# Work reordered from the end of attention to the router, and two of four input batches scaled on ScalarE

### What is the reference?

```python
def _chunk_decompose(x):           # chunks of 64 rows
    ch_bias = (max(xp) + min(xp)) / 2          # per chunk and channel
    xz = xp - ch_bias
    scale = ...                                # from the chunk's and the channels' maxima
    return clip(round(xz / scale), -8, 7) * scale, ch_bias

h = h + attn(layernorm(h))
#   proj = result @ W_quantized + ch_bias @ W + bias ; softmax over 640 keys, 32 heads of 16
#   out  = r2 @ WO + cb2 @ o_weight.T + o_bias          (r2, cb2 of the context)
x = layernorm(h)
logits = x @ gate_w.T + gate_b                # 8 experts
top_vals, top_idx = top_k(logits, 2); routing = softmax(top_vals)
h = h + sum_e routing_e * expert_e(x)
```

### What was edited?

In `project`, ScalarE scales batches 2 and 3 (its own multiplications into the same buffer), and VectorE only rounds them. In `attend`, the sums of the early batches are read before the next group's loads, their inversion is cut in two halves after two groups of maxima, and the last wait for the context's stores and the loads behind it move into `route`; the buffers that those stores read live on. In `route`, the ten constants are loaded ahead of the late inverses and the first bias rows; the bias adds of batch 1 wait for batch 3's context; the gate product takes the rows before normalization and the logits are corrected after it by mean and deviation; the gates of a batch are mixed with the next batch's output product; places are found in two halves and the shares worked out after them.

```diff
 (project)
+            act.wait_ge(s_steps, 1)
+            for b in SCALED:                       # (2, 3)
+                act.wait_ge(s_centred[b // LAST], b + 1 if b < LAST else 1)
...
+                        ins = act.activation(x, x, ACT.Copy, scale=quant.s[:, i, b * NB + c:b * NB + c + 1])
+                ins.then_inc(s_scaled, 1)
...
             def quantize(b):
-                dve.wait_ge(s_centred[b // LAST], b + 1 if b < LAST else 1)
-                quant.apply(dve, chain, b, xT[:, b], qF[:, b], s_q)
+                if b in SCALED:
+                    dve.wait_ge(s_scaled, SCALED.index(b) + 1)
+                    quant.round(dve, chain, b, xT[:, b], qF[:, b], s_q)
+                else:
+                    dve.wait_ge(s_centred[0], b + 1)
+                    quant.apply(dve, chain, b, xT[:, b], qF[:, b], s_q)
 (attend, SyncE)
             for c in range(1, R + 1):
-                step(NI - 2, c)
                 if c == 1:
                     for u in range(2):
                         sp.wait_ge(s_ost[u], 8 * EARLY * HEADS // GH + 1)
                     sp.dma_start(sums[0:EARLY * HEADS], heads[0:EARLY * HEADS, HD]).then_inc(s_sumin, 16)
-                elif c == 2:
-                    sp.wait_ge(s_rs, 1)
+                step(NI - 2, c)
+                if c == 2:
+                    sp.wait_ge(s_rs, 2)
...
-            for u in range(2):
-                sp.wait_ge(s_ost[u], 8 * NG + 1)
-            load_late_sums(sp)
-            load_context(sp, EARLY)
 (attend, VectorE)
-                if c == 2:
+                if c >= 2:
+                    part = sums[0:EARLY * HEADS, (c - 2) * T // 2:(c - 1) * T // 2]
                     dve.wait_ge(s_sumin, 16)
-                    dve.reciprocal(sums[0:EARLY * HEADS], sums[0:EARLY * HEADS]).then_inc(s_rs, 1)
+                    dve.reciprocal(part, part).then_inc(s_rs, 1)
 (route, SyncE)
-            sp.wait_ge(s_rs, 2)
-            store_late_inverses(sp)
-            put_bias(0)
-            sp.wait_ge(s_rout, 16 + 16 * LATE_PARTS)
-            load_inverses(sp, EARLY)
+            for u in range(2):
+                sp.wait_ge(s_ost[u], 8 * (B * HEADS // 4) + 1)
+            load_late_sums(sp)
+            load_context(sp, EARLY)
             for dst, src in ((gw[:], ...), ...):      # ten constants
                 sp.dma_start(dst, src).then_inc(s_rin, 16)
+            sp.wait_ge(s_rs, 3)
+            store_late_inverses(sp)
+            put_bias(0)
+            sp.wait_ge(s_rout, 16 + 16 * LATE_PARTS)
+            load_inverses(sp, EARLY)
 (route, GpSimd)
                 pool.wait_ge(s_bout[b // EARLY], 16)
+                if b == 1:
+                    pool.wait_ge(s_ctx[EARLY], 16 * 2 * IT)
 (route, ScalarE)
             deviations(0)
-            scale(2)
+            scale(2, turned=0)
             centre(3)
-            scale(3, turned=0)
+            scale(3)
             for b in range(1, B):
+                turned_rows(b, range(GATES_FIRST))     # 3
                 deviations(b)
-                for r in range(b * COMPS, (b + 1) * COMPS):
-                    copy_turned(r)
+                turned_rows(b, range(GATES_FIRST, COMPS))
 (route, TensorE)
             def turn(r):
-                pe.wait_ge(s_xn, r + 1)
+                pe.wait_ge(s_h2, r + 1)
...
-                                      xn[:, r // COMPS % 2, r % COMPS, i * P:(i + 1) * P], ident[:])
+                    mm = pe.transpose(..., hs[:, r, i * P:(i + 1) * P], ident[:])
...
+            def gate_sums():
+                pe.wait_ge(s_bt, 2)
+                for i in range(IT):
+                    mm = pe.matmul(ps[:, 3, 0:EXP_N], ones[:], gw[:, i], start=i == 0, stop=i == IT - 1)
+                mm.then_inc(s_gsum, 1)
...
-            rows(0)
+            rows(0, range(COMPS))
+            pe.wait_ge(s_rin, 160)
+            gates(0, range(COMPS))
             last.tensor(pe, 0)
             bias_rows(1, last)
-            rows(1)
-            gates(0)
-            rows(2)
-            gates(1)
-            rows(3)
-            gates(2)
-            gates(3)
+            rows(1, range(COMPS))
+            gate_sums()
+            for b in range(1, B - 1):
+                gates(b, range(GATES_FIRST))
+                rows(b + 1, range(OB))
+                for c in range(GATES_FIRST, COMPS):
+                    gates(b, [c])
+                    rows(b + 1, [c])
+            gates(B - 1, range(COMPS))
+            logits(TILES - 1)
...
-            for k, cols in enumerate((slice(0, 2), slice(2, NS))):
-                pe.wait_ge(s_place, k + 1)
+            for n in range(PAIRS):                     # the tokens
+                if n % TILES == 0:
+                    pe.wait_ge(s_place, n // TILES + 1)
...
+            for k in range(NS - 2):                    # shares, one part at a time
+                pe.wait_ge(s_share, k + 1)
                 for n in range(PAIRS):
...
 (route, VectorE)
+            chain(dve.tensor_tensor(wk[:], spread(mv[:, :, 0]), ps[:, 3, 0:EXP_N]..., ALU.mult))
             dve.wait_ge(s_lg, TILES)
-            chain(dve.tensor_tensor(lg[:], ps[:, 7, ...], gbias[:]..., ALU.add))
+            chain(dve.tensor_tensor(lg[:], ps[:, 7, ...], wk[:], ALU.subtract))
+            chain(dve.tensor_tensor(lg[:], lg[:], spread(sd[:]), ALU.mult))
+            chain(dve.tensor_tensor(lg[:], lg[:], gbias[:]..., ALU.add))
...
-            dve.wait_ge(s_e, 1)
-            ...                                        # shares of the two experts, in three parts
             dve.wait_ge(s_rank, 1)
...
-            dve.tensor_tensor(lane_is, ...).then_inc(s_place, 1)
+            for k in range(TOPK):
+                dve.tensor_tensor(lane_is[:, k * TILES:(k + 1) * TILES], ...).then_inc(s_place, 1)
+            dve.wait_ge(s_e, 1)
+            ...                                        # the shares, here
...
-            chain(weighted(0))
-            chain(weighted(1))
...
             dve.tensor_scalar(slot_token[:], idf, 0.0, None, ALU.max).then_inc(s_tok, 1)
-            weighted(2).then_inc(s_place, 1)
+            for k in range(NS - 2):
+                weighted(k).then_inc(s_share, 1)
```

More of the change, by code:

```diff
@@ L177, in early_fusion_kernel @@
         s_oin = ctx.enter_context(nc.semaphore("o_inputs_in"))
+        osb = [sb(f"osb{u}", [P, T], c=middle) for u in range(2)]
+        s_ost = [ctx.enter_context(nc.semaphore(f"context_out{u}")) for u in range(2)]
         def load_o(sp):
@@ L927, in project @@
         s_var, s_std, s_xn, s_turn, s_xT = (sem(n) for n in ("variances", "deviations", "normed", "turned", "normed_turned"))
-        s_q = sem("quantized")
+        s_q, s_scaled = sem("quantized"), sem("scaled_by_scalar")
         s_bmm, s_bt, s_btt, s_bparts, s_pturn, s_biasT, s_sel = (sem(n) for n in (
@@ L941, in project @@
         s_scales, s_gtok = sem("chunk_scales_ready"), sem("token_scales_ready")
+        s_steps = sem("chunk_steps_inverted")
         LAST = B - 1
+        SCALED = (2, 3)
         QK = [(w, o, b) for w in range(2) for b in range(B) for o in range(IT)]
@@ L1003, in _ @@
                 act.copy(gtok[rows], g[rows, :, half]).then_inc(s_gtok, 1)
+            act.wait_ge(s_steps, 1)
+            for b in SCALED:
+                act.wait_ge(s_centred[b // LAST], b + 1 if b < LAST else 1)
+                for i in range(IT):
+                    for c in range(NB):
+                        x = xT[:, b, i, c * CHUNK:(c + 1) * CHUNK]
+                        ins = act.activation(x, x, ACT.Copy, scale=quant.s[:, i, b * NB + c:b * NB + c + 1])
+                ins.then_inc(s_scaled, 1)
             act.wait_ge(s_pturn, 1)
@@ L1110, in _ @@
             quant.scales(dve, chain, 0, s_scales)
+            dve.sem_inc(s_steps, 1)
             def quantize(b):
-                dve.wait_ge(s_centred[b // LAST], b + 1 if b < LAST else 1)
-                quant.apply(dve, chain, b, xT[:, b], qF[:, b], s_q)
+                if b in SCALED:
[4 more added lines that the diff above has]
+                    quant.apply(dve, chain, b, xT[:, b], qF[:, b], s_q)
             def bias_parts():
@@ L1222, in attend @@
         nmT = [sb(f"nmT{u}", [GH * KT, P], BF16) for u in range(2)]
-        osb = [sb(f"osb{u}", [P, T]) for u in range(2)]
+        osb = g["osb"]
         stage = xT4[:].rearrange("p b i t -> p (b i t)")
@@ L1236, in attend @@
         s_oev = sem("context_copied")
-        s_ost = [sem(f"context_out{u}") for u in range(2)]
+        s_ost = g["s_ost"]
         s_wf, s_wst = ([sem(f"{n}{u}") for u in range(2)] for n in ("expert_part_in", "expert_part_out"))
@@ L1312, in _ @@
                     load_inverses(sp, 1)
-                else:
+                elif c == 4:
                     load_context(sp, 2)
@@ L1582, in route @@
     s_ctx, s_sumin, s_rs, s_rout, s_centred = (g[n] for n in ("s_ctx", "s_sumin", "s_rs", "s_rout", "s_centred"))
+    s_ost, load_late_sums, load_context = (g[n] for n in ("s_ost", "load_late_sums", "load_context"))
```

(77 more changed lines are left out.)

### Where does the old version spend its time?

How to read it: one execution, slowest core, us unless ns; L and a number is a source line. 1 busy time by engine, 2 the same in 40 slices (tenths; PEclk the granted TensorE clock), 3 DMA queues, 4 the chain that set the end, 5 groups by cost and what they waited for, 6 DMA issues and landing times. The chain is left out here.

```text
span 1633.0 us, 29916 instructions
## 1 busy us (share of the span) xinstructions
PE 1250.6 (77%) x10109; PEld 725.9 (44%) x10230; DVE 1195.4 (73%) x2040; ACT 840.8 (51%) x1752; POOL 368.3 (23%) x229
## 2 busy tenths in 40 slices
PE   0248257838899999999997988328549999999993
PEld 0236223313344444444443433005447777777772
DVE  7985999978888888888886878379655555555551
ACT  3675323523667777677775757753114444444441
POOL 4000200021334443333330021100022323323321
PEclk9958668966999999999998999657569999999997
DMA  5000305996666777777654662654359999999965
GB/s 163 0 1 1 114 0 186 304 233 154 185 185 183 197 192 193 207 200 203 183 142 77 128 163 83 114 110 150 133 181 360 313 309 310 308 305 310 307 190 148
DMA packets 115228, 294.92 MB, mean 181 GB/s; under 512 B 20006, under 2 KB 54822, under 8 KB 104676
## 3 DMA queue, kind: packets, MB, share of 16 engines
q1 hardware_dynamic: 90396, 210.09, 42.7%
q0 software_dynamic: 23712, 81.28, 18.6%
q10 hardware_dynamic: 1056, 2.79, 0.5%
HBM read 208.85 MB, written 90.32 MB: 183 GB/s over the span
## 5 line engine op out<-in xcount | busy, mean ns | idle before, releaser
L1505 ACT ACTIVATE pT<-p 128x512 f32<-128x512 f32 x800 | 422.3, 607 | 194.3 <-PE p L1396 107.8
L1468 DVE TENSOR_REDUCE mxa<-p 128x1 f32<-128x512 f32 x640 | 409.6, 681 | 106.0 <-PE p L1378 105.5
L1378 PE MATMUL p<-ks,qs 96*128 96x512 bf16 x640 | 255.1, 401 | 45.2 <-DMA vs<-d_v 24.1
L1396 PE MATMUL p<-qs,ks 128*128 128x512 bf16 x560 | 217.1, 388 | 33.0 <-DMA qs<-nmT 22.3
L1414 PE MATMUL p<-pT,vs 128*32 128x128 f32 (+1 forms) x2560 | 207.3, 442 | 1.4 <-ACT pT L1505 1.4
L2160 PE MATMUL p<-x,w 128*128 128x256 bf16 (+1 forms) x1728 | 145.5, 246 | 0.0
L2160 PEld LDWEIGHTS p<-x,w 128*128 128x128 bf16 x1728 | 133.5, 98 | 13.8
L1414 PEld LDWEIGHTS p<-pT,vs 128*32 128x32 f32 x2560 | 67.1, 109 | 154.2 <-issue 109.7
L2130 POOL DMA_INDIRECT d_acc<-yo,slot_row x47 | 74.6, 1588 | 266.7 <-DVE yo L2278 233.0
L1378 PEld LDWEIGHTS p<-ks,qs 96*128 96x128 bf16 x640 | 62.5, 98 | 148.7 <-DVE mxa L1468 59.3
L1346 POOL CAST xT<-xT 128x2048 bf16<-128x2048 f32 x24 | 45.4, 1891 | 300.4 <-PE p L1414 288.6
(11 more groups left out here) (413 smaller groups left out, 1981.3 us busy)
## 6 DMA issues: line engine op xcount, KB each, us to landing
w<-d_w SPq DMA_DIRECT2D x18, 2048.0 KB, 10.0
d_w<-xT POOLq DMA_DIRECT2D x24, 1024.0 KB, 6.4
shared<-d_w SPq DMA_DIRECT2D x10, 2048.0 KB, 7.7
w<-d_w SPq DMA_DIRECT2D x18, 1024.0 KB, 10.8
xT<-in_w1T POOLq DMA_DIRECT2D x16, 1024.0 KB, 10.8
qs<-d_q SPq DMA_DIRECT2D x192, 80.0 KB, 3.6
ks<-d_k SPq DMA_DIRECT2D x192, 80.0 KB, 3.7
d_v<-xT SPq DMA_DIRECT2D x20, 512.0 KB, 4.6
```

Source lines behind the costliest of these rows:

```text
L1378: mm = pe.matmul(out, qs[u][0:STACK, h, q], ks[u][0:STACK, h, 0:512], start=True, stop=True)
L1396: mm = pe.matmul(out, ks[u][:, h, k], qs[u][:, h, 0:512], start=True, stop=True)
L1468: dve.tensor_reduce(mxa[u][:, h, qt:qt + 1], bank, AX.X, ALU.max, negate=True).then_inc(s_mfree, 1)
L1505: act.activation(dst, ps[:, second_bank(c, s)], ACT.Exp).then_inc(s_p, 1)
```

### How fast was the old version?

| | |
|---|---|
| median of 3 | 1636.45 us (1632.8 to 1639.46) |
| the profiled execution's own time | 1634.87 us |
| its span in the trace | 1633.0 us |
| granted TensorE clock, mean | 0.89 of full speed |
| TensorE busy | 1250.6 us (77%) |
| VectorE busy | 1195.4 us (73%) |
| ScalarE busy | 840.8 us (51%) |
| GpSimd busy | 368.3 us (23%) |

### What did the forecast say?

The prediction saw the change acting at two places where TensorE isn't the limit, with VectorE's chain bounding from attention's end on. Terms 5.6 + 11 - 2.6 + 9.7 + 1 = 24.7 us off 1636.5 gave 1612 us, range 1603 to 1623.

### What happened to the run time?

The kernel now needs 2.5% less time.

The changed kernel takes 1598.17 us (median of 4, 1592.26 to 1599.01); the kernel before takes 1637.95 us (median of 4, one run more than were shown). The ratio is 0.9754, 95% interval 0.9719 to 0.9788. The profiled execution took 1598.82 us, its span is 1597.0 us, and the granted clock 0.90. The forecast was 1612 us, with a range from 1603 to 1623, so the kernel is faster than the whole range: the gain is 40 us where 25 were expected.

A forecast was written before the change was run, and what follows sets the result against it.

The forecast's parts named there:

- the loss of 2.6: In `route`, TensorE does batch 0's gates, which wait for ScalarE's copies, ahead of the last batch's scales: 2.6 us lost.
- Scaling on ScalarE, 5.6 us: In the input quantization, ScalarE takes two of VectorE's four scaling passes of 2.82 us, taking 5.6 us off the path.
- The start of the next stage, 6.4 us sooner: After attention, without SyncE's last context loads, the stage starts about 6.4 us sooner, saving nothing: VectorE waits for bias rows.
- Bias rows of batch 0 at 1052 to 1056 us, 11 us saved: In `route`, store still leaving at 1044 to 1049, batch 0's adds no longer share their queue: 11 us saved.
- The prediction's comparison: For batch 0's adds in `route`: two adds issued alone took 2.23 us and landed before they were missed.
- 9.7 us from the logits: At the router, logits from rows before normalization end VectorE's 10.8 us idling; small operations cost 1.0, so 9.7 us saved.
- 1 us from the places and shares: At the router's end, token list 2.6 us sooner, but three share-product sweeps of about 3.3 us end the stage: 1 us saved.
- The way to slower: In attention, SyncE waits for both inverse halves, loads come late, TensorE loses a 24 us group, bias rows stay late: 1648 us.

### Why was the prediction wrong?

Measured, the change takes 39.8 us off the kernel by the medians and 36.0 by the two profiled executions, and what it takes off is waiting at four places: 8.1 us up to attention's start, 9.7 inside attention, 6.6 up to batch 0's first added row, 12.6 from there to the experts, less 1.0 in the experts. The main cause of the gain that was missed is the wait inside attention, and this is the step that failed: the prediction gave it no term at all. It said of the early sums only that SyncE's wait for both halves of their inverses might cost a group, and never asked what the part of the change that reads the sums earlier takes away. In the kernel before, VectorE idled 7.99 us for that read and then inverted for 4.15 us, TensorE was dry for 11.1 us, and attention took 673.6 us; in the changed kernel it takes 663.8.

Two runs show the cause. With the early read and the halved inversion alone, of all the change, the kernel before goes from 1635.2 to 1621.1 us (0.9921, 0.9894 to 0.9948), and its attention from 673.6 to 666.1. With only the read put back behind the group's loads the changed kernel goes from 1598.2 to 1610.8, its attention from 663.8 to 672.5, and the idle time of VectorE is back at 8.2 us. So of the 15 us that were missed (11.3 by the traces) the early read with the halved inversion is worth 14 by the medians and 7.5 to 9.7 by the traces, and the read alone 12.7 and 8.7. The other misses partly cancel: the bias rows gave 4.4 us less than forecast, while the start of attention gave 2.5 more, the loss of 2.6 didn't come, and the router gave 1.9 more, less 1.0 in the experts.

Step by step:

- **Scaling on ScalarE, 5.6 us.** Right as a mechanism: the first query product is read 6.5 us sooner (253.50 to 247.05), of which 0.7 was there before the first scaling pass. Too small as a term: attention starts 8.1 us sooner. TensorE's waiting time ahead of the third query product fell from 7.4 to 1.7 us, and it then ran at a granted clock of 1.00 where before it ran at 0.51 (the windows below). That the clock gave the 1.6 us is read from the traces and wasn't tried by itself.
- **The start of the next stage, 6.4 us sooner, "doesn't shorten anything by itself".** The stage starts 6.7 us sooner relative to attention's last copy. With the last loads put back into attention's block, batch 0's first row came 3.2 us later relative to that copy and the kernel took 1604.4 us. So it does shorten something, about half of itself: without it the bias store leaves 5.9 us later, and 2.7 of these are made good between the store and the first row. What makes that stretch shorter there wasn't tried.
- **Bias rows of batch 0 at 1052 to 1056 us, 11 us saved, because the adds of batches 1 and 2 no longer share their queue.** This step failed too. It expected the store no sooner than before (1044 to 1049 us) and the adds much faster behind it. It was the other way round: relative to attention's last copy the store leaves 6.6 us sooner, as the ten constants ahead of it are issued in 5.1 us while VectorE still works on the late inverses, and from the store to the first row it takes 22.5 us in both kernels. VectorE waits 14.4 us for the adds, as long as before (14.2). With the other batches' adds let go at once it is only 2.7 us worse. What the two adds share the DMA engines with is the 1.3 MB of inverses for batch 3, sent half a microsecond ahead of them: with these sent once the adds had landed, the adds took 10.1 us instead of 18.7 and the kernel took 1590.3 us where the changed kernel takes 1598.2. The prediction's comparison was with batch 3's two adds, and it misread them twice: they had nothing beside them, and their 2.23 us is the time in which GpSimd issued them. From issue to landing they took 7.9 us in the median, by the trace of the kernel before. The Trainium skill, "DMA: Bandwidth & Descriptors", section "Queues, rings and completion order", says that each DMA engine takes turns between the queues that have work for it; the run with the inverses held back agrees, as adds from GpSimd's queue were slowed by loads from SyncE's.
- **2.6 us lost as batch 0's gates stand ahead of the last batch's scales on TensorE.** Not so: the fifth row's gate product is issued only with the next row's, so TensorE was free for the scales, and VectorE waited 0.47 us for them, as before. From batch 0's first row to the first of batch 1 it takes 36.3 us (before 36.4).
- **9.7 us from the logits.** Right: VectorE waits for nothing ahead of them, where it idled 10.8 us before, and the correction costs two operations of 0.33 us on the path. From batch 1's first row to the gate bias the time fell from 61.4 to 50.8 us; some 1 us of it comes from small waits ahead of batch 2's rows that the mixed order of gates and rows took away.
- **1 us from the places and shares, as three sweeps of share products on TensorE of 3.3 us each end the stage.** The size was off, and the engine named: the token list comes 3.0 us sooner behind the gate bias, the stage's end gives back 1.2, so 1.7 remain. The three sweeps of share products took 1.8, 1.8 and 1.35 us, not 3.3 each, and don't end the stage. GpSimd's gathers do.
- **The way to slower: SyncE waits for both halves of the early inverses and is late with a group's loads, 1648 us.** It didn't come: in the changed kernel the second half is done at 893.6 us, SyncE has issued the group's last load by 894.0, and the inverses' store follows at 894.04. The price was off as well: an attention group takes 21 us (673.6 us for 32), not 24, and even with 24 the case adds up to 1647 us (1636.5 + 24 - 13.7).

How the clock reads in windows. The columns are the stretch, its length, busy time (and instructions) of TensorE, its weight loads, VectorE, ScalarE and GpSimd, then the granted clock, the DMA share and GB/s. Before, then after:

```profile
246.00:254.00 8.00, 1.07 (x5) 0.23 (x3) 5.97 (x7) 0.00 (x0) 1.80 (x1) 0.71 0.00 0
254.00:260.00 6.00, 5.56 (x21) 2.71 (x22) 4.92 (x8) 3.62 (x5) 0.00 (x0) 0.51 0.27 87
```

```profile
246.00:254.00 8.00, 6.23 (x40) 3.20 (x40) 6.95 (x10) 4.35 (x6) 0.95 (x1) 1.00 0.29 95
254.00:260.00 6.00, 5.35 (x32) 2.48 (x31) 6.00 (x9) 3.12 (x5) 0.00 (x0) 1.00 0.72 241
```

After 7.4 us without work TensorE's next products run at 0.51, which is 1.2 GHz, and in 5.6 busy us it gets 21 matmuls done; with a pause of 1.7 us the clock is 1.00, 2.4 GHz, and 5.35 busy us hold 32.

### What carries over to other kernels?

Ask of every part of a change, the small ones too, which idle time of the trace before it ends; a wait of 8 us for one small transfer, on an engine that is 73% busy, is found by listing the longest single waits of every stage, not by the stage's totals. Where in an issuing engine's program a transfer stands can be worth more than what it moves. Before counting on a transfer to run as fast as a lonely one did, look at what every other queue sends in those microseconds, not only at its own.

### What did the runs show of the hardware?

- Loads of one queue nearly double the time of adds in another: two accumulating transfers of 640 KB each took 18.7 us beside 1.3 MB of inverses and 10.1 us without them, and the inverses took 16.8 and 7.3 us. They read rows of DRAM repeatedly for many partitions, as the adds do; which of the two matters, the shared engines or these reads, wasn't tried.
- GpSimd's issue of a gather is slower while VectorE runs. With three passes over bf16 tiles beside it (1160.25 to 1166.4) the second and third gather took 1.62 and 1.67 us; with VectorE idle they take 0.95:

```profile
1161.16 2.17 POOL L149 DMA_INDIRECT wTq<-d_x,slot_token  x1 [86.67 <-DVE slot_token L2063]
1163.64 1.62 POOL L149 DMA_INDIRECT wTq<-d_x,slot_token  x1 [0.31 <-issue]
1165.57 1.67 POOL L149 DMA_INDIRECT wTq<-d_x,slot_token  x1 [0.30 <-issue]
1167.54 0.96 POOL L149 DMA_INDIRECT wTq<-d_x,slot_token  x1 [0.30 <-issue]
```

  The stage's end waits for them: the experts start 3.5 us behind the last gather's issue in both kernels (1206.64 to 1210.22 before, 1169.75 to 1173.23 after). This is the 1.2 us given back. The Trainium skill, "SBUF — State Buffer", section "SBUF: two separate sides", says that VectorE and GpSimd share one pair of ports into SBUF as an exclusive lock, and that a VectorE operation with two inputs in SBUF takes it only against a GpSimd operation that reads SBUF. The three passes have two inputs in SBUF, and the issues beside them are 0.7 us longer. So the trace agrees in direction, but no run here shows whether the issue of a gather reads SBUF, or that it is this port.
- The ten constants took 17.7 us to issue from SyncE's queue before (1046.3 to 1064.0), with the bias adds and the inverses under way, and 5.1 us after (1011.3 to 1016.4), ahead of them.
